# A window-attention block on one core: the order of each engine's step, the loads at the start and the split of the first weights changed

### What is the reference?

```python
h = _ln(roll(x), ln1_g, ln1_b)
q, k, v = split(h @ w_qkv)                      # 96 -> 3 x 384, then cut into windows and heads
dots = q @ k^T * HEAD_DIM ** (-0.5) + pos_emb[rel] + shift masks
attn = softmax(dots)
x = x + roll_back((attn @ v) @ w_out + b_out)   # 384 -> 96
h = _ln(x, ln2_g, ln2_b)
out = x + gelu(h @ w_mlp1 + b_mlp1) @ w_mlp2 + b_mlp2   # 96 -> 384 -> 96
```

### What does the change do?

All engines' `step` lists are put in another order, x is fetched one step further ahead, and the results are stored in an earlier step. In TensorE's list the third pair's scores, the last P times v, the next block's first two q and k chunks and the last up chunk move from the head of a step to the end of the one before; v of pairs 0 and 1, the first up chunk and the last k chunk stand in one run. At the start, the identity is loaded behind the first block of x, the second block of x third, 33 matmuls of 32x32 on the identity are added, and the q and k weights are scaled and split before the v weights. GpSimd's and ScalarE's lists are reordered in the same manner as VectorE's, and ScalarE's copy of the upper v weights moves into its step -1; they are left out here.

```diff
-AHEAD, BEHIND = 2, 3
+AHEAD, BEHIND = 3, 3
...
+        ROW_BANKS = (o_ps[:, 0], o_ps[:, 1], pT_ps[:, :])
...
-                (ident_loaded, ident[:, :], identity),
...
+            def load_block(b):
+                eng.dma_start(x_in[:, b.ring(4)].rearrange("p a n -> p (a n)"),
+                              x[b.base:b.base + 1].rearrange("a p n -> (a p) n")).then_inc(x_loaded[b.ring(4)], 16)
+
+                if b.base < EARLY:
+                    return
-                eng.dma_start(x_in[:, b.ring(4)].rearrange("p a n -> p (a n)"),
-                              x[b.base:b.base + 1].rearrange("a p n -> (a p) n")).then_inc(x_loaded[b.ring(4)], 16)
+                load_block(b)
+            load_block(Block(0))
+            eng.dma_start(ident[:, :], identity).then_inc(ident_loaded, 16)
+            for n in range(1, EARLY):
+                load_block(Block(n))
+            load_rest(eng)
+
-                load(s + 2)
-                if (s + 2).is_block(0):
-
-                    load_rest(eng)
-                store(s - 3)
+                load(s + 3)
+                store(s - 2)
...
-            for c in range(3):
-                eng.wait_ge(aug_ready, c + 2)
+            def upper(c, parts):
+                eng.wait_ge(aug_ready, parts)
+
+            upper(0, 3)
+            upper(1, 4)
+
+            def wv_upper():
+                upper(2, 6)
...
-            def split_wqkv():
+            def gain(c):
+                cols = slice(INNER * c, INNER * c + INNER)
+                eng.tensor_scalar(wqkv_aug[0:DIM, cols], wqkv_raw[:, cols], norm_sb[:, 0:1], None, ALU.mult).then_inc(aug_ready, 1)
+
+            def bias_row(c):
+                eng.wait_ge(row_made, c + 1)
+                eng.tensor_copy(wqkv_aug[DIM:AUG, INNER * c:INNER * c + INNER], ROW_BANKS[c][0:1, 0:INNER]).then_inc(aug_ready, 1)
+
+            def lower(c):
+                cols = slice(INNER * c, INNER * c + INNER)
+                eng.wait_ge(w_hi_ready, c + 1)
+                eng.tensor_tensor(wqkv_lo[:, cols], wqkv_aug[:, cols], wqkv_hi[:, cols].bitcast(F32), ALU.subtract)\
+                   .then_inc(w_lo_ready, 1)
+
+            def split_wq_wk():
                 eng.wait_ge(qkv_loaded, 16 * QKV_LOADS)
-                eng.tensor_scalar(wqkv_aug[0:DIM, :], wqkv_raw[:, :], norm_sb[:, 0:1], None, ALU.mult).then_inc(aug_ready, 1)
-                parts = [slice(INNER * c, INNER * c + INNER) for c in range(3)]
-                for c, (cols, bank) in enumerate(zip(parts, (o_ps[:, 0], o_ps[:, 1], pT_ps[:, :]))):
-                    eng.wait_ge(row_made, c + 1)
-                    eng.tensor_copy(wqkv_aug[DIM:AUG, cols], bank[0:1, 0:INNER]).then_inc(aug_ready, 1)
-
-                for c, cols in enumerate(parts):
-                    eng.wait_ge(w_hi_ready, c + 1)
-                    eng.tensor_tensor(wqkv_lo[:, cols], wqkv_aug[:, cols], wqkv_hi[:, cols].bitcast(F32), ALU.subtract)\
-                       .then_inc(w_lo_ready, 1)
+                gain(0)
+                gain(1)
+                bias_row(0)
+                bias_row(1)
+                lower(0)
+                lower(1)
+
+            def split_wv():
+                gain(2)
+                bias_row(2)
+                lower(2)
                 eng.wait_ge(zeroed, ZEROED)
             def scale_w1():
-                maximum(s - 1, 0)
-                statistics2(s - 2, 0)
-                softmax_sum(s - 2, 3)
-                reciprocal(s - 2, 3)
-                tanh_argument(s - 3, 0)
-                residual(s - 2, 1)
-                gelu(s - 3, 0)
-                softmax_sum(s - 1, 0)
-                add_bias(s - 1, 1)
-                statistics1(s + 1)
-                reciprocal(s - 1, 0)
-                tanh_argument(s - 3, 1)
-                statistics2(s - 2, 1)
-                residual(s - 2, 2)
-                hT_lower(s)
-                gelu(s - 3, 1)
-                statistics2(s - 2, 2)
-                maximum(s - 1, 1)
-                add_bias(s - 1, 2)
-                maximum(s - 1, 2)
-                tanh_argument(s - 3, 2)
-                residual(s - 2, 3)
-                statistics2(s - 2, 3)
-                await_statistics2(s - 2)
-                aggregate2(s - 2)
-                await_statistics1(s + 1)
-                aggregate1(s + 1)
-                variance2(s - 2)
-                variance1(s + 1)
-                if (s + 1).is_block(0):
-                    split_wqkv()
-                gelu(s - 3, 2)
-                softmax_sum(s - 1, 1)
-                add_bias(s - 1, 3)
-                reciprocal(s - 1, 1)
-                softmax_sum(s - 1, 2)
-                result(s - 3)
-                maximum(s - 1, 3)
-                reciprocal(s - 1, 2)
-                if (s - 2).is_block(0):
-                    w1_lower()
-                h2T_lower(s - 2)
-                residual(s - 1, 0)
+                statistics1(s + 2)
                 if s.is_block(0):
                     add_pos()
                     scale_w1()
                 add_bias(s, 0)
+                statistics2(s - 1, 0)
+                maximum(s, 0)
+                residual(s - 1, 1)
+                gelu(s - 2, 0)
+                await_statistics1(s + 2)
+                aggregate1(s + 2)
+                add_bias(s, 1)
+                maximum(s, 1)
+                softmax_sum(s, 0)
+                statistics2(s - 1, 1)
+                reciprocal(s, 0)
+                residual(s - 1, 2)
+                tanh_argument(s - 2, 1)
+                hT_lower(s + 1)
+                if (s + 1).is_block(0):
+                    split_wv()
+                statistics2(s - 1, 2)
+                softmax_sum(s, 1)
+                reciprocal(s, 1)
+                gelu(s - 2, 1)
+                residual(s - 1, 3)
+                statistics2(s - 1, 3)
+                variance1(s + 2)
+                if (s + 2).is_block(0):
+                    split_wq_wk()
+                await_statistics2(s - 1)
+                aggregate2(s - 1)
+                variance2(s - 1)
+                add_bias(s, 2)
+                maximum(s, 2)
+                tanh_argument(s - 2, 2)
+                add_bias(s, 3)
+                gelu(s - 2, 2)
+                maximum(s, 3)
+                softmax_sum(s, 2)
+                if (s - 1).is_block(0):
+                    w1_lower()
+                h2T_lower(s - 1)
+                residual(s, 0)
+                reciprocal(s, 2)
+                result(s - 2)
+                softmax_sum(s, 3)
+                reciprocal(s, 3)
+                tanh_argument(s - 1, 0)
             run_steps(eng, step)
         @block.tensor
         def _(eng):
+            eng.wait_ge(ident_loaded, 16)
+
+            for _ in range(WARM_UP):
+                eng.matmul(up_ps[0:32, 0:32], ident[0:32, 0:32], ident[0:32, 0:32], start=True, stop=True)
             eng.wait_ge(qkv_loaded, 16 * QKV_LOADS)
-            for c, bank in enumerate((o_ps[:, 0], o_ps[:, 1], pT_ps[:, :])):
-                eng.matmul(bank[0:1, 0:INNER], norm_sb[:, 1:2], wqkv_raw[:, INNER * c:INNER * c + INNER],
+            def make_row(c):
+                eng.matmul(ROW_BANKS[c][0:1, 0:INNER], norm_sb[:, 1:2], wqkv_raw[:, INNER * c:INNER * c + INNER],
                            start=True, stop=True).then_inc(row_made, 1)
-            eng.wait_ge(ident_loaded, 16)
+
+            make_row(0)
+            make_row(1)
             def pos_and_w1_row():
...
-                        eng.wait_ge(w_lo_ready, 3)
+                        eng.wait_ge(w_lo_ready, 1)
                 else:
                     eng.wait_ge(qk_ready, b.count(2 * CH, n))
+                    if b.is_block(0) and n == 1:
+                        eng.wait_ge(w_lo_ready, 2)
                 c = QK_ORDER[n]
                 cols = slice(128 * c, 128 * c + 128)
                 three_passes(qk_ps[:, 0:BTOK], (wqkv_hi[:, cols], wqkv_lo[:, cols]), (hT_hi[:, :], hT_lo[:, :]))\
             @stage
             def v_pair(b, p):
+                if b.is_block(0) and p == 0:
+                    eng.wait_ge(w_lo_ready, 3)
                 if p == 0:
                     eng.wait_ge(hi_apart_ready, b.count(1, 1))
                     eng.wait_ge(lo_apart_ready, b.count(1, 1))
...
-                scores(s - 1, 2)
-                probs_times_v(s - 2, 3)
-                qk_chunk(s, 0)
-                transpose_probs(s - 1, 0, 0)
-                up_chunk(s - 3, 2)
-                qk_chunk(s, 1)
-                transpose_probs(s - 1, 0, 1)
-                project(s - 2, 3)
-                qk_chunk(s, 2)
                 probs_times_v(s - 1, 0)
                 scores(s - 1, 3)
+                qk_chunk(s, 2)
+                project(s - 1, 0)
+                transpose_probs(s - 1, 1, 1)
+                h2T_block(s - 2)
                 qk_chunk(s, 3)
                 down_block(s - 3)
                 qk_chunk(s, 4)
-                h2T_block(s - 2)
```

(89 more changed lines are left out.)

### What does the profiler show before the change?

How to read it: one execution, slowest core, us unless ns; L and a number is a source line. 1 busy time by engine, 2 the same in 40 slices (tenths; PEclk the granted TensorE clock), 3 DMA queues, 4 the chain that set the end, 5 groups by cost and what they waited for, 6 DMA issues and landing times.

```text
span 2688.7 us, 146911 instructions
## 1 busy us (share of the span) xinstructions
PE 2652.1 (99%) x64394; PEld 2421.7 (90%) x64394; DVE 2232.8 (83%) x6028; ACT 1946.1 (72%) x4613; POOL 2100.9 (78%) x2061
## 2 busy tenths in 40 slices
PE   7999999999999999999999999999999999999997
PEld 5899999999999999999999999999999999999996
DVE  4888888888888888888888888888888888888885
ACT  3777777777777777777777777777777777777774
POOL 4887887788788878877887887788788778878874
PEclk9999999999999999999999999999999999999998
DMA  1000000000000000000000000000000000000000
GB/s 29 18 18 17 19 19 17 17 19 19 17 20 19 17 17 19 19 17 19 19 17 17 19 19 17 19 20 17 17 19 19 17 17 22 17 17 19 19 15 11
DMA packets 31712, 49.18 MB, mean 18 GB/s; under 512 B 5555, under 2 KB 30981, under 8 KB 31077
## 3 DMA queue, kind: packets, MB, share of 16 engines
q1 hardware_dynamic: 30740, 39.34, 4.9%
q10 hardware_dynamic: 336, 0.44, 0.1%
HBM read 20.51 MB, written 19.27 MB: 15 GB/s over the span
## 4 chain that ended last, share of the span: by engine, by line
PE 98%; DVE 0%; POOL 0%; SPq 0%; ACT 0%; issue 0%; DMA 0%; DVEq 0%
PE qk_ps L830 18%; PE s_ps L928 13%; PE pT_ps L942 13%; PE o_ps L960 11%; PE up_ps L909 11%; PE v_ps L830 10%; PE o_ps L973 10%; PE up_ps L830 8%; PE qk_ps L840 2%; PE v_ps L881 2%; SPq L241 0%; DVE h_arg L736 0%; DMA x_in<-in_x 0%; ACT h_arg L516 0%; SPq L253 0%
## 5 line engine op out<-in xcount | busy, mean ns | idle before, releaser
L388 POOL TENSOR_TENSOR probs<-s_sb,s_rec 113x588 f32<-113x588 f32 x512 | 601.5, 1175 | 271.1 <-DVE s_rec L683 264.1
L381 POOL TENSOR_TENSOR s_sb<-s_sb,s_max 113x588 f32<-113x588 f32 x512 | 601.0, 1174 | 257.3 <-DVE s_max L670 238.7
L662 DVE TENSOR_TENSOR s_sb<-s_ps,bias_sb 113x588 f32<-113x588 f32 x512 | 389.3, 760 | 212.4 <-PE s_ps L928 212.2
L497 ACT ACTIVATE pT<-pT_ps 113x294 f32<-113x294 f32 x1024 | 428.9, 419 | 161.0 <-PE pT_ps L942 160.5
L942 PE MATMUL pT_ps<-ident,probs 113*113 113x113 f32 x3072 | 497.1, 270 | 1.5 <-POOL probs L388 1.5
L942 PEld LDWEIGHTS pT_ps<-ident,probs 113*113 113x113 f32 x3072 | 433.6, 178 | 22.3 <-POOL probs L388 2.0
L928 PEld LDWEIGHTS s_ps<-k_sb,q_sb 32*49 32x49 f32 x24576 | 329.1, 121 | 85.0 <-issue 33.4
L670 DVE TENSOR_REDUCE s_max<-s_sb 113x12 f32<-113x588 f32 x512 | 388.1, 758 | 8.8
L928 PE MATMUL s_ps<-k_sb,q_sb 32*49 32x49 f32 x24576 | 393.3, 207 | 0.0
L676 DVE TENSOR_REDUCE s_sum<-s_sb 113x12 f32<-113x588 f32 x512 | 379.8, 742 | 9.8 <-ACT s_sb L488 6.8
L472 ACT ACTIVATE q_sb<-qk_ps 128x392 f32<-128x392 f32 x384 | 191.0, 497 | 270.6 <-PE qk_ps L830 255.1
(11 more groups left out here) (78 smaller groups left out, 5566.1 us busy)
## 6 DMA issues: line engine op xcount, KB each, us to landing
x_in<-in_x SPq DMA_DIRECT2D x128, 147.0 KB
out<-x SPq DMA_DIRECT2D x128, 147.0 KB
wqkv_raw<-in_w_qkv ACTq DMA_DIRECT2D x1, 432.0 KB, 4.8
w_raw<-in_w_mlp SPq DMA_DIRECT2D x2, 144.0 KB
bias_sb<-in_mask SPq DMA_DIRECT2D x1, 173.0 KB
wout_sb<-in_w_out SPq DMA_DIRECT2D x1, 144.0 KB
pos_sb<-in_pos_emb SPq DMA_DIRECT2D x7, 1.3 KB
ident<-in_identity SPq DMA_DIRECT2D x1, 64.0 KB, 2.4
```

Source lines behind the costliest of these rows:

```text
L381: eng.tensor_tensor(at, at, s_max[:, p].unsqueeze(2).broadcast_to([SPAN, HEADS, TOK]), ALU.subtract).then_inc(shifted, 1)
L388: eng.tensor_tensor(probs[:, p].rearrange("q h w j -> q (h w) j")[:, :, 0:TOK], s_sb[:, p].rearrange("q b c (w j) -> q (b c w) j", w=2), s ...
L497: eng.activation(pT[:, p % 2, CH * half:CH * half + CH].rearrange("q c h i -> q (c h) i"), pT_ps[0:SPAN, 0:CH * 128].rearrange("q (c i) -> ...
L662: eng.tensor_tensor(s_sb[:, p], s_ps[0:SPAN, :, 0:CH * ROWS].rearrange("q b (c m) -> q b c m", c=CH), bias_of(b, p).unsqueeze(1).unsqueeze ...
```

### What were the times without the change?

| what | before |
|---|---|
| median of 3 runs | 2696.31 us (2696.29 to 2696.88) |
| the profiled execution | 2690.55 us, its span 2688.7 us |
| TensorE matmul busy in the span | 2652.1 us (99%) |
| VectorE / ScalarE / GpSimd busy | 83% / 72% / 78% |
| TensorE matmul busy, 1000 to 1168 us | 168.00 of 168.00 us |
| the same, 0 to 20 / 20 to 40 / 40 to 60 / 60 to 80 us | 6.39 / 17.07 / 19.38 / 18.37 us |
| the same, 2640 to 2660 / 2660 to 2680 / 2680 to 2689 us | 16.46 / 10.15 / 4.31 us |
| first matmul; first scores | 6.47 us; 31.66 us |
| instruction fetches of the queue that brings most code | 512 packets, 8.39 MB |

### Faster or slower?

Faster: a run takes 1.4% less time than it did.

The changed kernel takes 2659.68 us (median of 4 runs, 2658.16 to 2660.38) where the kernel before takes 2696.3 us: a ratio of 0.9863 with a 95% interval of 0.9846 to 0.9880. It is faster by 1.2 to 1.5%.

What follows compares the result with a forecast made beforehand. The prediction took TensorE, busy without a gap, to bound the kernel. From 2696 us it took 14 us for the steps and 8 us for the fill: 2674 us, between 2654 and 2696.

Steps and rivals of the forecast that it cites:

- TensorE sets the time, and the change leaves its work as it is: Steady part: TensorE is busy without a gap, 20.47 us per step; only its order changes, so no full-array work is saved.
- The third of the six q and k chunks waits behind a projection, 0.08 us per step: TensorE's step: third q chunk starts 0.54 us after its projection, v 0.46 us; the new order removes these 0.08 us.
- The three-pass products stand in seven runs instead of ten, 0.03 us per step: TensorE's step: fewer separate runs of three-pass products, estimated to save 0.03 us per step.
- The steady part, 14 us: All 128 steps: about 0.11 us saved in each, 14 us in all.
- Fill and drain are 67 us: Start and end of the kernel: the rest beside 2620 of the 2689 us, put at about 67 us.
- The fill, 8 us: Start: VectorE's 4.00 us wait for x of block 1 goes, first chunk starts at 11 to 12 us; 8 us gained.
- The small matmuls cost nothing, and no stall of instruction supply on either side: Start: the 33 matmuls run before the weights land, at no cost; no instruction-fetch stall counted before or after.
- The slower way, VectorE late for the result or the residual: Steps: VectorE half of a 0.74 us operation late in each gives 2721 us; chance of slower 0.10.
- The drain keeps its chain: End of the kernel: the chain stays as before, with no gain or loss counted.

Runs made afterwards that it cites:

- the empty instructions: The changed kernel with its 33 small matmuls replaced by 132 empty TensorE instructions, which the built program did not hold: 2671.96 us, ratio 0.9919.

### Why was the prediction right, and where it was not?

The forecast was 2674 us with a range of 2654 to 2696 us; measured were 2659.68 us. Way and range hold, the size is low by 14 us: it had 22 us of gain where the medians show 36.6 us. That the time fell well inside the range is in part luck: the steps gained twice what was forecast, the fill less, and the place where the 33 added matmuls put the rest of the code, on which 17 us hang, was put at nothing without a reason.

The main cause of the outcome is shorter steps, and in them two waits that vanished. TensorE's step went from 20.484 to 20.247 us, 0.237 us times 123 or 29.2 us of the 30.3 us by which the spans differ. Half of it, 0.12 us per step, is a wait of the down group's first weight load for a gelu on VectorE. Moving that gelu alone in the kernel before, between two groups of layer-norm aggregates, cut the step to 20.369 us and the time to 0.9943 of before (0.9929 to 0.9958), 15 us, with TensorE's order untouched. The other wait, 0.09 us per step, stood ahead of the third q and k chunk, whose one PSUM bank ScalarE had not emptied; it is read from the rows. The gain also hangs on the 33 small matmuls at the start: without them the time was 17 us higher.

A step is one turn of TensorE's list, a three-pass product is one made of three fp32r matmuls. The forecast's parts, one by one:

- *TensorE sets the time, and the change leaves its work as it is.* Right. Scores and P times v stood side by side four times a step in both orders, and took 0.694 and 0.604 to 0.605 us per group in both. They brought nothing.
- *The third of the six q and k chunks waits behind a projection, 0.08 us per step.* Right by the trace: 0.09 us. It is argued from the rows, as no run took this wait away alone.
- *The three-pass products stand in seven runs instead of ten, 0.03 us per step.* The forecast named no row for this price. It bore out: one run more in the changed kernel lengthened the step by 0.009 us, three make 0.03 us.
- *The steady part, 14 us.* This is the term that was mis-sized: it measured 29.2 us over 123 steps. It took the gapless matmul rows for a TensorE that waits for nothing else, and missed the wait at the down group. The page of the kernel before had it: 31.0 us of idle time of that group's weight loads, released by the gelu. The matmul behind a late load starts late, though the row ahead still counts as busy.
- *Fill and drain are 67 us.* A slip: 2689 less 2620 us is 69 us. The sum does not use it.
- *The fill, 8 us.* Too high: 3.8 us were left by block 3. Its mechanism held. VectorE's 4.00 us wait for x of block 1 went, and with the loads at the start alone reordered in the kernel before, the first chunk came 3.65 us earlier. But the chunk came at 13.22 us, not at 11 to 12, as VectorE still makes the statistics of block 1 ahead of the lower half. Part was lost again behind it: the granted clock fell to 0.81 between 50 and 55 us and to 0.76 between 70 and 75 us, where the kernel before kept 1.00. What is left varies: with the same start of the program but two neighbours in TensorE's step swapped, the last scores of block 3 came at 100.60 us, 7.7 us earlier than before, and without the 33 matmuls at 103.84 us, 4.5 us earlier.
- *The small matmuls cost nothing, and no stall of instruction supply on either side.* Half right. The changed kernel shows no such stall, but only with them: without the 33 matmuls it took 2675.83 us, a ratio of 0.9928 instead of 0.9863, and the steps stopped, for 0.15 us in the mean, after the tenth of the 48 matmuls of one group. The order and these 33 matmuls have to be taken together; the order without them gives about half of the gain.
- *The slower way, VectorE late for the result or the residual.* It did not come. No wait of that kind stands on TensorE in the steady part.
- *The drain keeps its chain.* It grew by 2.7 us, from block 126's last scores on. In that stretch TensorE was busy for 46.21 us with as many matmuls as before in 43.07 us, at a granted clock of 0.77 instead of 0.86. In the three runs that alter one thing in the changed kernel the stretch took 61.4 to 62.3 us, at 0.82. So the clock goes with most of the loss; why it was lower is open.

How the 33 matmuls work was not tested by a run of its own, but the traces point to the place of the code behind them. Without them the stop is at the same matmul in two runs on two chips, with no semaphore wait. TensorE's code comes in packets of 16384 bytes, four per step of 1024 instructions, and all stops, those at a second place and the two in the kernel before included, lie whole multiples of 256 instructions apart, to within one instruction: at the end of a block. The matmuls with their weight loads move these ends by half a block. In the changed kernel the closest packet ends 3.5 us ahead of the next block, without the 33 matmuls 1.4 us ahead, and there it stops. The Trainium skill, "Runtime: NRT & Kernel Launch", section "Instruction fetch mechanics", says that an engine's instructions are refilled in blocks of 16 KiB, 256 instructions, and that crossing a block is mostly hidden. Packet size and block agree, and so does the changed kernel, which shows no stop; read so, the 0.15 us are a crossing that isn't hidden. The other reading, that the work in the first 8 us matters, has little left: without the 33 matmuls block 3 came no later (103.84 against 104.50 us), and it gives no reason for a stop at a block's end 2500 us on. What stays open is a run that shifts the code without that work: the empty instructions meant for it never reached the program. Moving the 33 matmuls to a later place, or taking 64, would tell; neither was tried.

### What carries over to other kernels?

Where TensorE looks busy without a gap, read its weight loads by releaser as well. The down group's load started together with its matmul instead of 0.17 us ahead, and that was a wait, at 0.12 us per step. The sign alone is not enough: the loads of the scores and of P times v start with their matmul even where they wait for nothing, and where the third pair's transposes were swapped with v of the second pair, 29.9 us of such idle time came with a step only 0.009 us longer. Compare the time from group to group with a place or run where nothing is awaited. Before moving the work that feeds it, follow what stands behind it on the other engines. The same gelu, moved past two aggregates instead of one, removed the same wait and made a larger one (20.525 against 20.369 us per step).

A dense stretch of small matmuls can lose time at a fixed place, with no semaphore to blame. Compare the distance between starts of each group over many steps: here 61 of 62 distances were equal within 0.01 us, and one was 0.155 us too long.

### What did the runs show of the hardware?

- One more switch between fp32r products and fp32 ones cost 0.01 us at the one place tried (20.255 against 20.247 us per step). The first fp32r matmul behind a switch took 0.26 to 0.29 us to the next one, where most others took 0.17 to 0.19 us, but the fp32 transposes ahead of it took 0.227 instead of 0.388 us.
- TensorE's code came in packets of 16384 bytes, one for every 256 instructions. Where a packet ended 3.5 us ahead of the next block there was no stop; 1.4 us ahead, with groups of 48 small matmuls, most steps stopped.
- Thirty-three 32x32 matmuls, 3.72 us of work while TensorE would be idle, are worth 17 us of 2660 in this order (ratios 0.9863 and 0.9928), all of it in the later steps.
- In the fill, fp32r products of 392 columns followed one another every 0.33 us, at the level of 1.2 GHz, though the granted clock reads 1.00 from 30 to 45 us in both kernels, and from some point every 0.18 us, at that of 2.4 GHz. Before, that point was 53.9 us; in the changed kernel it was 44.9 us, but TensorE fell back from 48.3 to 51.9 us and from 68.9 to 72.8 us, after waits of 0.59 us at 45.9 us, and of 0.98 and 0.91 us at 66.4 and 68.1 us. The 9 us head start was mostly lost. The small matmuls did not bring it: without them that point was 43.5 us.
